# Attention scores as pairs of 64-row matmuls, with VectorE's and ScalarE's orders changed around them

## Chip, cores and metric

One core of one Trainium2 chip runs the whole program. The metric is the device time of one execution in microseconds (us); lower is better. The time before is 668.56 us, the median of 3 runs.

## What is computed

The reference takes `x` (4 x 1024 tokens of width 256) and a context of 77 keys for each of the 4 batches. It adds a cross attention and then a mixture-of-experts layer, each behind a layer norm. The change lies in the attention alone, of which this is the core:

```python
q, k, v = _proj(query, Wq, bq), _proj(key, Wk, bk), _proj(value, Wv, bv)   # 16 heads of 16 channels
scores = jnp.einsum('bhqd,bhkd->bhqk', q, k) / np.sqrt(DK)
scores = jnp.where(m == 0, jnp.float32(-1000000000.0), scores)
p = jax.nn.softmax(scores, axis=-1)
x = jnp.einsum('bhqk,bhkd->bhqd', p, v)
return jnp.einsum('bsd,ed->bse', x, Wo) + bo
```

Everything is in float32. The kernel gets this precision from a high and a low part of each operand: a product is three matmuls, high by high, high by low and low by high (`PASSES`).

## The kernel before

The 4096 tokens form eight groups of 512, and a group has four tiles of 128 tokens (t = 0 to 3). The attention stage is a software pipeline of steps s = -1 to 7, written out by hand for each of the engines. In step s the engines compute the attention of group s, the output projection, second norm and gate of group s - 1, and the first norm and the queries of group s + 1. A shared projection, the routed experts and the final sums follow the stage.

**Keys.** `kbd` holds the keys of a batch as block-diagonal matrices: for each half of the heads (8 heads x 16 channels = 128 rows) 8 x 77 = 616 columns, where a head's 77 columns are nonzero only in the 16 rows of its channels. One matmul of 128 rows thus gives the scores of several heads, and most of what it multiplies is zero.

**Scores** (`scores`; its matmuls go through the helper `product`, so the profile has them at L1360, `ps<-kbd,qT`). The 1232 columns of a tile lie in three PSUM banks of 6, 6 and 4 heads. There are four products, 462 columns into bank 0, 154 and 308 into bank 1, 308 into bank 2, so 12 matmuls a tile. Each bank waits until the softmax of the tile before has subtracted from it (`sub_done`), and its last matmul tells VectorE (`s_done`).

**Softmax** (VectorE, L1002 and L1009). `top(j)` takes the maximum of bank j for each head, `below(j)` subtracts it and writes `prob`. The order is top 0, top 1, below 0, top 2, below 1, below 2. ScalarE then takes the exponential of the whole tile (`exp_tile`, L699).

**Transposes and values.** TensorE transposes `prob` in three parts of 4, 4 and 2 chunks (`probs_T`, L1426), ScalarE takes each part out of PSUM (`probT_tile`, L707), and `probs_V` (L1437) multiplies with the values. VectorE divides by the sum (`norm`, L1026 and L1030).

**Order in a step.** Each engine runs its list in order and waits where something is missing.
- TensorE: scores 0, transposes of `attn` of the group before (L1353), scores 1, output projection (L1360, `wo_sb`), transposes of tile 0, scores 2, values 0, tile 1, transposes of `xn2` (L1353), scores 3, transposes of tile 2 parts 0 and 1, gate logits (L1480), transposes of `xn` (L1353), tile 2 part 2, values 2, tile 3 parts 0 and 1, first half of the queries (L1360, `wq_sb`), ranks, tile 3 part 2, second half, values 3.
- VectorE: softmax 0, low part of `attnT` (L925), softmax 1, `x1` and its statistics, norm 0, softmax 2, statistics of the next `xa` (L909), norm 1, low part of `x2T`, softmax 3, routing, low part of `xnT`, norm 2, routing weights and positions, low part of `qT`, norm 3.
- ScalarE: high part of `attnT` (L733), exp 0, then the parts of tiles 0 and 1 with exp 1 between them and four pairs of scaled rows (`scale_rows`, L725, from step 2 on) spread over them, `xn2` (L714), exp 2, high part of `x2T`, `xn` of the next group (L714), tile 2 parts 0 and 1, gate logits out (`gate_out`, L738), tile 2 part 2, high part of `xnT`, exp 3, `etop_exp`, tile 3, high part of `qT`.

The gate logits and the transposes of `xn` share a PSUM bank, so these transposes wait for `gate_out`.

Of the kernel before, what the change touches and what calls it, by code (L numbers as in the profile page):

```python
# [14 lines left out]
P = 128  # L15
B, S, D = 4, 1024, 256
SK = 77
H, DK = 16, 16
# [5 lines left out]
GB_B = S // GT  # L24
TT = GT // P
DC = D // P
IC = I2 // P
HH = H // DC
# [23 lines left out]

HI, LO = 0, 1
PASSES = ((HI, HI), (HI, LO), (LO, HI))


def chunk_head(c):
# [32 lines left out]
def xattn_ffn_kernel(nc, x, ctxT, mask, mask_rows, wq, wk, wv, wo, bq, bk, bv, bo, gate, w13, w2, b13, b2,  # L90
# [7 lines left out]
    with ExitStack() as ctx:  # L98
# [6 lines left out]
        def event(name, per=1):  # L105
            return Event(sem(name), per)
# [13 lines left out]
        kbd = sb1("kbd", [P, B, 2, DC, HH * SK], F32R)  # L120
# [125 lines left out]
        def sb3(name, shape, dt=F32):  # L246
# [52 lines left out]
        xnT_done, xnT_hi, xnT_lo, q_done, q_hi, q_lo = (event(n, DC) for n in (  # L299
            "xnT_done", "xnT_hi", "xnT_lo", "q_done", "q_hi", "q_lo"))  # L300
        s_done, mx_done = event("s_done", 3 * TT), event("mx_done", 3 * TT)
        sub_done = event("sub_done", 3 * TT)
        exp_done, pv_done, rs_done, norm_done = (event(n, TT) for n in (
            "exp_done", "pv_done", "rs_done", "norm_done"))
# [384 lines left out]
        def _(act):  # L689
# [7 lines left out]
            def exp_tile(s, t):  # L697
                sub_done.wait(act, s, 3 * t + 2)
                nc.scalar.activation(prob[:, t % 2, 0:HK], prob[:, t % 2, 0:HK], ACT.Exp).then_inc(exp_done.sem, 1)  # L699

            def probT_tile(s, t, parts=(0, 1, 2)):
                for j in parts:
                    pt_done.wait(act, s, 3 * t + j)
                    if j == 0:
                        pv_done.wait(act, s, t - 1)
                    n = min(4, NCH - 4 * j)
                    nc.scalar.activation(probT[:, 4 * j:4 * j + n, :],  # L707
                                         PTB[(3 * t + j) % 2][:, 0:n * P].rearrange("p (c t) -> p c t", t=P),
                                         ACT.Copy).then_inc(pt_ev.sem, 1)
# [8 lines left out]
            def scale_rows(g, tiles):  # L718

                if tiles[0] == 0:  # L720
                    w_ok.wait(act, g)
                    scat.wait(act, g - 2)
                for t in tiles:
                    for k in range(2):
                        last = nc.scalar.activation(scaled[:, g % 2, k * TT + t, 0:D], xn2[:, t, :], ACT.Copy,  # L725
                                                    scale=wtop[:, t, k:k + 1])
                if tiles[-1] == TT - 1:
                    last.then_inc(scaled_ok.sem, 1)
# [38 lines left out]
            def step(s, ffn, att, front):  # L767
                if ffn:
                    high(s - 1, attnT, GB, aT_done, aT_hi)
                behind = ffn and not (isinstance(s, int) and s == 1)  # L770
                if att:
                    exp_tile(s, 0)
                    if behind:
                        scale_rows(s - 2, (0,))
                    probT_tile(s, 0, (0,))
                    if behind:
                        scale_rows(s - 2, (1,))
                    probT_tile(s, 0, (1, 2))
                    exp_tile(s, 1)
                    if behind:  # L780
                        scale_rows(s - 2, (2,))
                    probT_tile(s, 1, (0,))
                    if behind:
                        scale_rows(s - 2, (3,))
                    probT_tile(s, 1, (1, 2))
                if ffn:
                    x2T_done.wait(act, s - 2)
                    scaled_ok.wait(act, s - 2)
                    normalise(s - 1, x1, rs2, nm2, ln2_nm, xn2, xn2_ok)
                if att:  # L790
                    exp_tile(s, 2)
                if ffn:
                    x2t_out.wait(act, s - 2)
                    gate_done.wait(act, s - 2)
                    high(s - 1, x2T, GB, x2T_done, x2T_hi)
                if front:
                    xnT_done.wait(act, s)
                    normalise(s + 1, xa, rs1, nm1, ln1_nm, xn, xn_ok)
                if isinstance(s, int) and s == -1:
                    weights_high()  # L800
                if att:
                    probT_tile(s, 2, (0, 1))
                if ffn:
                    gate_out(s - 1)
                if att:
                    probT_tile(s, 2, (2,))
                if front:
                    q_done.wait(act, s)
                    high(s + 1, xnT, GB, xnT_done, xnT_hi)
                if att:  # L810
                    exp_tile(s, 3)
                if ffn:
                    etop_exp(s - 1)
                if att:
                    probT_tile(s, 3)
                if front:
                    s_done.wait(act, s)
                    if isinstance(s, int) and s == -1:
                        act.wait_ge(s_bias, 16 * 4)
                    for c in range(DC):  # L820
                        q_done.wait(act, s + 1, c)
                        nc.scalar.activation(qT[:, HI, c, :], GB[c][:, :], ACT.Identity,
                                             bias=bq_sb[:, c:c + 1]).then_inc(q_hi.sem, 1)
# [74 lines left out]
        def _(dve):  # L898
# [96 lines left out]
            def softmax(s, t):  # L995
                pr = prob[:, t % 2, 0:HK].rearrange("p (h k) -> p h k", k=SK)

                def top(j):
                    h0, h1 = BANK_HEADS[j]
                    sub_done.wait(dve, s, 3 * (t - 1) + j)  # L1000
                    s_done.wait(dve, s, 3 * t + j)
                    nc.vector.reduce_max(mx[:, h0:h1],  # L1002
                                         SB[j][:, 0:(h1 - h0) * SK].rearrange("p (h k) -> p h k", k=SK),
                                         axis=AX).then_inc(mx_done.sem, 1)

                def below(j):
                    h0, h1 = BANK_HEADS[j]
                    mx_done.wait(dve, s, 3 * t + j)
                    nc.vector.tensor_tensor(pr[:, h0:h1, :],  # L1009
                                            SB[j][:, 0:(h1 - h0) * SK].rearrange("p (h k) -> p h k", k=SK),  # L1010
                                            mx[:, h0:h1].unsqueeze(2).broadcast_to([P, h1 - h0, SK]),
                                            ALU.subtract).then_inc(sub_done.sem, 1)

                top(0)
                top(1)
                pt_done.wait(dve, s, 3 * (t - 2) + 2)
                below(0)
                top(2)
                below(1)
                below(2)  # L1020

            def norm(s, t):
# [326 lines left out]
        def _(pe):  # L1349
# [42 lines left out]
            def scores(s, t):  # L1392
                if t == 0:
                    q_lo.wait(pe, s)
                if isinstance(s, int) and s < GB_B * 2 and s % GB_B == 0 and t == 0:
                    pe.wait_ge(s_kbd, 1 if s == 0 else B)
                b = bass.ds(s // GB_B, 1)

                def score(o, half, c0, c1):
                    return product(o, lambda hl: qT[:, hl, half, t * P:(t + 1) * P],  # L1400
                                   lambda hl: kbd[:, b, hl, half, c0:c1].rearrange("p a n -> p (a n)"))

                if isinstance(s, int) and s == 0 and t == 0:
                    pe.wait_ge(s_vaug, B)
                n0, n1 = 6 * SK, HH * SK
                sub_done.wait(pe, s, 3 * (t - 1))
                score(SB[0][:, 0:n0], 0, 0, n0).then_inc(s_done.sem, 1)
                sub_done.wait(pe, s, 3 * (t - 1) + 1)
                score(SB[1][:, 0:n1 - n0], 0, n0, n1)
                score(SB[1][:, n1 - n0:n0], 1, 0, 2 * n0 - n1).then_inc(s_done.sem, 1)  # L1410
                sub_done.wait(pe, s, 3 * (t - 1) + 2)
                score(SB[2][:, 0:2 * (n1 - n0)], 1, 2 * n0 - n1, n1).then_inc(s_done.sem, 1)

            def probs_T(s, t, parts):

# [70 lines left out]
            def step(s, ffn, att, front):  # L1486
# [28 lines left out]
                if ffn:  # L1515
                    gate_logits(g)
                elif att:
                    pick_values(3, GB)
                if front:
                    xn_ok.wait(pe, s + 1)  # L1520
                    if ffn:
                        lgs_ok.wait(pe, g)
                    elif att:
                        pe.wait_ge(s_vblk, B)
                    transpose4(xn, GB, xnT_done)
                if att:
                    probs_T(s, 2, (2,))
                    probs_V(s, 2)
                    probs_T(s, 3, (0, 1))
                def q_half(c):  # L1530
# [216 lines left out]
```

## Time and profile before

| | us |
|---|---|
| median of 3 runs (668.32 to 668.81) | 668.56 |
| the profiled execution | 665.46 |
| its span, first to last instruction | 663.3 |
| attention stage, steps 0 to 7 | about 28 to 302 |
| one step in the middle of the stage | 34.56 |
| TensorE busy in this step | 32.46 |
| VectorE busy in this step | 27.51 |
| ScalarE busy in this step | 21.95 |

A busy engine of this profile is one that has an instruction in flight, and matmuls overlap, so TensorE's share is not its share of the peak. [...]

### The profile page before, as it was taken

What the parts mean: (1) busy time and instruction counts of PE and PEld (TensorE: products, weight loads), DVE (VectorE), ACT (ScalarE), POOL (GpSimd) and SP (SyncE); (2) the same over time, 40 slices, a digit from 0 to 9 for tenths busy, and PEclk for the clock granted to TensorE, in tenths of its full rate; (3) what the DMA queues carried; (4) which work ended last, traced back from release to release, by engine and by line L of the source; (5) the groups of instructions that cost most, each with busy time, mean ns of one, the idle gap of its engine ahead of it and who ended that gap; (6) DMA issues with size and microseconds to landing.
All of it is one profiled execution on the core that took longest, in us unless ns stands there. A gap on an engine that the chain in (4) does not pass through costs nothing.

```text
span 663.3 us, 13550 instructions
## 1 busy us (share of the span) xinstructions
PE 607.2 (92%) x4000; PEld 537.8 (81%) x4000; DVE 488.9 (74%) x1180; ACT 309.6 (47%) x631; POOL 225.2 (34%) x337
## 2 busy tenths in 40 slices
PE   5799999999999999996889989999999999999994
PEld 3599888888889888895778777888888888878884
DVE  4975878787777878773557667788888788856665
ACT  2244556657575748474664343334344333422221
POOL 3019020716152525361328302444444444430000
PEclk9798999999999899997989989999999999999999
DMA  7101222423232313156696775333333333338984
GB/s 258 32 2 32 65 96 64 148 77 141 84 129 85 131 55 124 56 161 221 225 351 214 277 258 201 100 98 105 105 100 96 98 112 98 97 125 283 318 285 147
DMA packets 58793, 93.74 MB, mean 141 GB/s; under 512 B 5768, under 2 KB 48008, under 8 KB 56424
## 3 DMA queue, kind: packets, MB, share of 16 engines
q1 hardware_dynamic: 50784, 72.55, 33.5%
q0 software_dynamic: 7136, 19.96, 8.3%
q8 instruction: 33, 0.54, 0.4%
q10 hardware_dynamic: 808, 0.42, 0.3%
q14 instruction: 32, 0.26, 0.1%
HBM read 54.09 MB, written 38.83 MB: 140 GB/s over the span
## 4 chain that ended last, share of the span: by engine, by line
PE 48%; DVE 16%; DMA 14%; ACT 9%; issue 8%; POOL 3%; SPq 1%; DVEq 0%; POOLq 0%; ACTq 0%
PE ps L1360 33%; PE ps L1437 6%; DMA ys_scratch<-ye,yidx 6%; DMA xs<-xs_scratch 4%; PE ps L1426 3%; DVE prob L1009 3%; DMA w_raw<-in_w 2%; ACT xn L714 2%; DVE st L909 2%; DVE mx L1002 2%; PE ps L1634 1%; PE ps L1353 1%; PE ps L1386 1%; DVE attnT L925 1%; DVE gf L1216 1%
## 5 line engine op out<-in xcount | busy, mean ns | idle before, releaser
L1360 PE MATMUL ps<-we_sb,xsT 128*128 x426 | 110.4, 394 | 0.0
L680 POOL DMA_INDIRECT ys_scratch<-ye,yidx x71 | 69.6, 980 | 110.0 <-DMA ys_scratch<-ye,yidx 81.5
L1360 PE MATMUL ps<-x2t_sb,sw_sb 128*128 (+1 forms) x384 | 96.8, 403 | 4.8 <-DMA x2t_sb<-x2t_scratch 4.8
L1360 PEld LDWEIGHTS ps<-x2t_sb,sw_sb 128*128 128x128 f32 x384 | 72.7, 196 | 19.1 <-issue 5.0
L1360 PEld LDWEIGHTS ps<-we_sb,xsT 128*128 128x128 f32 x426 | 75.2, 188 | 12.4
L1437 PE MATMUL ps<-vblk,probT 128*128 128x102 f32 x640 | 79.6, 280 | 0.0
L1437 PEld LDWEIGHTS ps<-vblk,probT 128*128 128x128 f32 x640 | 77.6, 197 | 1.4
L872 ACT ACTIVATE hT<-ps 128x256 fp32r<-128x256 f32 x71 | 27.3, 384 | 106.1 <-PE ps L1657 106.1
L707 ACT ACTIVATE probT<-ps 128x512 f32<-128x512 f32 (+1 forms) x96 | 47.3, 520 | 62.0 <-PE ps L1426 61.8
L624 POOL DMA_INDIRECT xs_scratch<-scaled,posi x64 | 66.5, 1039 | 23.7 <-issue 16.8
L1360 PE MATMUL ps<-kbd,qT 128*128 128x308 f32 (+2 forms) x384 | 68.4, 324 | 1.4 <-DVE prob L1009 0.9
L1360 PE MATMUL ps<-we_sb,hT 128*128 x426 | 68.4, 296 | 0.3 <-DVE hT L1287 0.3
L1281 DVE TENSOR_TENSOR hb<-ps,b_sb 128x512 f32<-128x512 f32 x71 | 49.1, 692 | 25.3 <-PE ps L1360 25.3
L592 POOL TENSOR_SCALAR ve<-mv 128x4 f32<-128x4 f32 x16 | 3.6, 227 | 182.8 <-DVE mv L914 182.7
L1360 PEld LDWEIGHTS ps<-sw_sb,gs 128*128 128x128 f32 x384 | 51.1, 197 | 14.5 <-DVE gs L1221 7.9
L1360 PE MATMUL ps<-sw_sb,gs 128*128 128x256 f32 x384 | 53.8, 291 | 9.9 <-DVE gs L1221 9.8
L1360 PEld LDWEIGHTS ps<-kbd,qT 128*128 128x128 f32 x384 | 55.9, 190 | 8.3 <-DVE prob L1009 6.5
L1360 PEld LDWEIGHTS ps<-we_sb,hT 128*128 128x128 f32 x426 | 55.3, 189 | 0.5 <-issue 0.5
L1002 DVE TENSOR_REDUCE mx<-ps 128x6 f32<-128x462 f32 (+1 forms) x96 | 53.3, 575 | 1.3 <-PE ps L1360 0.3
L1009 DVE TENSOR_TENSOR prob<-ps,mx 128x462 f32<-128x462 f32 (+1 forms) x96 | 52.5, 573 | 0.0
L1426 PE MATMUL ps<-cst,prob 128*128 128x128 f32 x320 | 46.9, 277 | 3.8 <-ACT probT L707 2.0
L1216 DVE TENSOR_TENSOR gf<-ga,ps 128x512 f32<-128x512 f32 x32 | 21.9, 683 | 35.0 <-ACT ga L833 35.0
(154 smaller groups left out, 1032.5 us busy)
## 6 DMA issues: line engine op xcount, KB each, us to landing
xs<-xs_scratch SPq DMA_DIRECT2D x71, 130.0 KB, 2.1
x2t_scratch<-x2T SPq DMA_DIRECT2D x8, 1024.0 KB
x2t_sb<-x2t_scratch SPq DMA_DIRECT2D x8, 1024.0 KB
xa<-in_x SPq DMA_DIRECT2D x8, 512.0 KB, 4.0
xr<-in_x SPq DMA_DIRECT2D x8, 512.0 KB, 4.8
x_scratch<-x SPq DMA_DIRECT2D x8, 512.0 KB, 3.2
x_sb<-x_scratch SPq DMA_DIRECT2D x8, 512.0 KB, 5.6
w_raw<-in_w SPq DMA_DIRECT2D x8, 512.0 KB, 4.4
```

Source lines behind the costliest of these rows:

```text
L624: pool.indirect_dma_start(xs_d, bass.IndirectOffsetOnAxis(posi[:, i:i + 1], 0), scaled[:, g % 2, i, :], None,).then_inc(scat.sem, 16)
L680: pool.indirect_dma_start(ys_d, bass.IndirectOffsetOnAxis(yidx[:, j:j + 1], 0), ye[:, j, :], None).then_inc(y_out[j].sem, 16)
L707: nc.scalar.activation(probT[:, 4 * j:4 * j + n, :], PTB[(3 * t + j) % 2][:, 0:n * P].rearrange("p (c t) -> p c t", t=P), ACT.Copy).then_i ...
L714: last = nc.scalar.activation(dst[:, t, :], src[:, t, :], ACT.Identity, bias=nm[:, t:t + 1], scale=rs[:, t:t + 1])
L872: nc.scalar.activation(hT[:, (j + 1) % 2, HI], ps[4 + (j + 1) % 2][:, 0:HID].rearrange("p (c t) -> p c t", t=P), ACT.Copy).then_inc(hT_hi. ...
L1002: nc.vector.reduce_max(mx[:, h0:h1], SB[j][:, 0:(h1 - h0) * SK].rearrange("p (h k) -> p h k", k=SK), axis=AX).then_inc(mx_done.sem, 1)
L1009: nc.vector.tensor_tensor(pr[:, h0:h1, :], SB[j][:, 0:(h1 - h0) * SK].rearrange("p (h k) -> p h k", k=SK), mx[:, h0:h1].unsqueeze(2).broad ...
L1216: nc.vector.tensor_tensor(gf[:, i % 2, :], ga[:, i % 2, :], ps[2 * (i % 2) + 1][:, :], ALU.mult).then_inc(gf_ok.sem, 1)
L1281: nc.vector.tensor_tensor(hb[:, j, :], ps[2 + j % 2][:, :], b13_sb[:, e, :].rearrange("p a n -> p (a n)"), ALU.add).then_inc(hb_ok.sem, 1)
L1360: ins = nc.tensor.matmul(o, lhsT(a), rhs(b), start=first and n == 0, stop=last and n == len(PASSES) - 1, **kw)
L1426: last = nc.tensor.transpose(PTB[(3 * t + j) % 2][:, (ch % 4) * P:(ch % 4 + 1) * P], prob[:, t % 2, ch * P:(ch + 1) * P], ident)
L1437: last = nc.tensor.matmul(PVB[:, c0:c0 + VN], probT[:, ch, :], vblk[:, b, ch, :].rearrange("p a n -> p (a n)"), start=(ch == 0), stop=(ch ...
```

## The change

- A tile's scores are 18 matmuls of 64 rows in nine pairs. One of a pair uses the upper 64 partitions of `qT` and `kbd`, the other the lower 64, and they write different banks. A matmul of 64 rows has 4 heads, so 308 columns, or 2 heads, 154 columns. The pairs are: bank 0 with bank 1 (308 columns, three passes), bank 0 with bank 2 (154), bank 1 with bank 2 (154).
- The heads' order in `Wq`, `bq`, `Wk` and `bk` is permuted on the host, so that the scores come out in the heads' own order.
- Before the third pair TensorE waits on a new semaphore, `low_done`, for its own second pair, because both write bank 2.
- The first pair now waits for the subtraction of bank 1 of the tile before, the second for that of bank 2.
- VectorE's order is top 0, top 1, below 0, below 1, top 2, below 2.
- ScalarE: the four pairs of scaled rows stand together behind exp 0; exp 3 stands between the gate logits and the last part of tile 2.
- TensorE: the transposes of tile 2 part 2 stand before those of `xn`.

```diff
+HALF_ROWS = P // 2
+SLOT_HEADS = (0, 1, 2, 3, 6, 7, 8, 9, 4, 5, 12, 13, 10, 11, 14, 15)
...
                     exp_tile(s, 0)
                     if behind:
-                        scale_rows(s - 2, (0,))
-                    probT_tile(s, 0, (0,))
-                    if behind:
-                        scale_rows(s - 2, (1,))
-                    probT_tile(s, 0, (1, 2))
+                        scale_rows(s - 2, (0, 1, 2, 3))
+                    probT_tile(s, 0)
                     exp_tile(s, 1)
-                    if behind:
-                        scale_rows(s - 2, (2,))
-                    probT_tile(s, 1, (0,))
-                    if behind:
-                        scale_rows(s - 2, (3,))
-                    probT_tile(s, 1, (1, 2))
+                    probT_tile(s, 1)
...
                 if att:
+                    exp_tile(s, 3)
                     probT_tile(s, 2, (2,))
                 if front:
                     q_done.wait(act, s)
                     high(s + 1, xnT, GB, xnT_done, xnT_hi)
-                if att:
-                    exp_tile(s, 3)
...
                 below(0)
+                below(1)
                 top(2)
-                below(1)
                 below(2)
...
-                def score(o, half, c0, c1):
-                    return product(o, lambda hl: qT[:, hl, half, t * P:(t + 1) * P],
-                                   lambda hl: kbd[:, b, hl, half, c0:c1].rearrange("p a n -> p (a n)"))
+                def score(bank, o0, rows, half, c0, n):
+
+                    r0 = rows * HALF_ROWS
+                    for m, (q, k) in enumerate(PASSES):
+                        yield nc.tensor.matmul(bank[:, o0:o0 + n], qT[r0:r0 + HALF_ROWS, q, half, t * P:(t + 1) * P],
+                                               kbd[r0:r0 + HALF_ROWS, b, k, half, c0:c0 + n],
+                                               start=m == 0, stop=m == len(PASSES) - 1)
+
+                def side_by_side(one, other):
+
+                    for done_one, done_other in zip(one, other):
+                        pass
+                    return done_one, done_other
...
-                n0, n1 = 6 * SK, HH * SK
-                sub_done.wait(pe, s, 3 * (t - 1))
-                score(SB[0][:, 0:n0], 0, 0, n0).then_inc(s_done.sem, 1)
+                n2, n4 = 2 * SK, 4 * SK
                 sub_done.wait(pe, s, 3 * (t - 1) + 1)
-                score(SB[1][:, 0:n1 - n0], 0, n0, n1)
-                score(SB[1][:, n1 - n0:n0], 1, 0, 2 * n0 - n1).then_inc(s_done.sem, 1)
+                side_by_side(score(SB[0], 0, 0, 0, 0, n4), score(SB[1], 0, 1, 0, n4, n4))
                 sub_done.wait(pe, s, 3 * (t - 1) + 2)
-                score(SB[2][:, 0:2 * (n1 - n0)], 1, 2 * n0 - n1, n1).then_inc(s_done.sem, 1)
+                done_a, done_low = side_by_side(score(SB[0], n4, 0, 1, 0, n2), score(SB[2], n2, 1, 1, n4 + n2, n2))
+                done_a.then_inc(s_done.sem, 1)
+                done_low.then_inc(low_done.sem, 1)
+                low_done.wait(pe, s, t)
+                done_b, done_c = side_by_side(score(SB[1], n4, 1, 1, n4, n2), score(SB[2], 0, 0, 1, n2, n2))
+                done_b.then_inc(s_done.sem, 1)
+                done_c.then_inc(s_done.sem, 1)
...
+                if att:
+                    probs_T(s, 2, (2,))
                 if front:
                     xn_ok.wait(pe, s + 1)
...
                     transpose4(xn, GB, xnT_done)
                 if att:
-                    probs_T(s, 2, (2,))
                     probs_V(s, 2)
```

## Rows read from the trace of the kernel before

**Rows 1.** The page, part 1: busy time, share of the span, instructions

```profile
PE 607.2 (92%) x4000; PEld 537.8 (81%) x4000; DVE 488.9 (74%) x1180; ACT 309.6 (47%) x631; POOL 225.2 (34%) x337
```

**Rows 2.** Windows, steps 4 and 5: length, busy by engine, clock, DMA, GB/s

```profile
167.35:201.91 34.56, 32.46 (x252) 29.88 (x251) 27.51 (x82) 21.95 (x42) 13.83 (x21) 1.00 0.32 108
201.91:237.55 35.64, 33.89 (x252) 31.48 (x251) 27.51 (x82) 21.96 (x42) 14.15 (x21) 0.95 0.32 107
```

**Rows 3.** The chain that ended last, step 4: start us, us, what

```profile
167.57 1.85 PE ps L1360 x12
...
172.84 3.10 PE ps L1360 x24
...
176.81 1.82 PE ps L1360 x12
178.63 0.22 PE ps L1426 x2
...
181.10 0.27 DVE rsum L1026
...
190.58 0.96 ACT probT L707 x2
...
191.79 1.06 PE ps L1353 x8
192.86 0.23 PE ps L1426 x2
...
195.60 0.04 issue
...
196.74 1.40 PE ps L1360 x6
...
202.13 1.86 PE ps L1360 x12
```

**Rows 4.** Timeline, step 4, waits of TensorE: start, us, instruction, idle before

```profile
191.79 1.06 PE L1353 MATMUL ps<-cst,xn 128*128 128x128 f32 x8 [0.63 <-ACT lgs L738]
...
195.64 0.86 PEld L1426 LDWEIGHTS ps<-cst,prob 128*128 128x128 f32 x8 [0.52 <-ACT prob L699]
```

**Rows 5.** Timeline of step 4, the weight loads of the gate logits

```profile
189.21 1.86 PEld L1480 LDWEIGHTS ps<-gate_sb,x2T 128*128 128x128 f32 x16
```

**Rows 6.** Groups by shape, step 4: busy us, mean ns of one

```profile
L1360 PE MATMUL ps<-kbd,qT 128*128 128x154 f32 x12 | 1.9, 272 | 0.0
```

**Rows 7.** Timeline of step 4, TensorE: the scores of tile 0

```profile
167.35 2.06 PE L1360 MATMUL ps<-kbd,qT 128*128 128x462 f32 x12
```

**Rows 8.** Timeline, step 4, VectorE: softmax of tile 0, second maximum on

```profile
169.09 0.64 DVE L1002 TENSOR_REDUCE mx<-ps 128x6 f32<-128x462 f32 x1
...
170.19 0.47 DVE L1002 TENSOR_REDUCE mx<-ps 128x4 f32<-128x308 f32 x1
170.57 1.01 DVE L1009 TENSOR_TENSOR prob<-ps,mx 128x462 f32<-128x462 f32 x2
```

**Rows 9.** Timeline, step 4, ScalarE: scaled rows, tile 0's first probT

```profile
172.76 0.89 ACT L725 ACTIVATE scaled<-xn,wtop 128x256 f32<-128x256 f32 x2
176.41 0.60 ACT L707 ACTIVATE probT<-ps 128x512 f32<-128x512 f32 x1 [2.76 <-PE ps L1426]
```

**Rows 10.** Timeline, step 4: last subtractions, gate logits out, last probT part

```profile
190.50 1.01 DVE L1009 TENSOR_TENSOR prob<-ps,mx 128x462 f32<-128x462 f32 x2
...
191.44 0.21 ACT L738 ACTIVATE lgs<-ps 128x64 f32<-128x64 f32 x1
...
193.11 0.38 ACT L707 ACTIVATE probT<-ps 128x256 f32<-128x256 f32 x1 [1.47 <-PE ps L1426]
```

**Rows 11.** Timeline of step 0, TensorE: the transposes of xn

```profile
52.89 1.64 PE L1353 MATMUL ps<-cst,xn 128*128 128x128 f32 x8 [0.87 <-DVE vblk L988]
```

**Rows 12.** Timeline, step 7, ScalarE: last scaled rows and xn2

```profile
286.63 0.90 ACT L725 ACTIVATE scaled<-xn,wtop 128x256 f32<-128x256 f32 x2
...
288.17 2.07 ACT L714 ACTIVATE xn<-x,nm,rs 128x256 f32<-128x256 f32 x4
```

**Rows 13.** Windows, in step 5: columns as in rows 2

```profile
227.30:230.70 3.40, 3.40 (x19) 3.40 (x18) 2.33 (x10) 2.59 (x5) 2.55 (x3) 0.50 0.56 199
```

More of the change, by code:

```diff
@@ L301, in xattn_ffn_kernel @@
         s_done, mx_done = event("s_done", 3 * TT), event("mx_done", 3 * TT)
+        low_done = event("low_done", TT)
         sub_done = event("sub_done", 3 * TT)
@@ L1396, in scores @@
                     pe.wait_ge(s_kbd, 1 if s == 0 else B)
-                b = bass.ds(s // GB_B, 1)
-                def score(o, half, c0, c1):
-                    return product(o, lambda hl: qT[:, hl, half, t * P:(t + 1) * P],
-                                   lambda hl: kbd[:, b, hl, half, c0:c1].rearrange("p a n -> p (a n)"))
-                if isinstance(s, int) and s == 0 and t == 0:
+                b = s // GB_B
+                def score(bank, o0, rows, half, c0, n):
[8 more added lines that the diff above has]
+                    return done_one, done_other
+                if s == 0 and t == 0:
                     pe.wait_ge(s_vaug, B)
-                n0, n1 = 6 * SK, HH * SK
-                sub_done.wait(pe, s, 3 * (t - 1))
-                score(SB[0][:, 0:n0], 0, 0, n0).then_inc(s_done.sem, 1)
+                n2, n4 = 2 * SK, 4 * SK
                 sub_done.wait(pe, s, 3 * (t - 1) + 1)
-                score(SB[1][:, 0:n1 - n0], 0, n0, n1)
-                score(SB[1][:, n1 - n0:n0], 1, 0, 2 * n0 - n1).then_inc(s_done.sem, 1)
+                side_by_side(score(SB[0], 0, 0, 0, 0, n4), score(SB[1], 0, 1, 0, n4, n4))
                 sub_done.wait(pe, s, 3 * (t - 1) + 2)
-                score(SB[2][:, 0:2 * (n1 - n0)], 1, 2 * n0 - n1, n1).then_inc(s_done.sem, 1)
+                done_a, done_low = side_by_side(score(SB[0], n4, 0, 1, 0, n2), score(SB[2], n2, 1, 1, n4 + n2, n2))
[5 more added lines that the diff above has]
+                done_c.then_inc(s_done.sem, 1)
             def probs_T(s, t, parts):
@@ L1720 @@
     consts[:, C_TAILID:C_TAILID + 2 * E] = 2 * TOK + np.arange(2 * E) * P + row[:, None]
+    by_slot = np.concatenate([np.arange(h * DK, (h + 1) * DK) for h in SLOT_HEADS])
+    for name in ("Wq", "bq", "Wk", "bk"):
+        a[name] = a[name][by_slot]
     ctx = a["ctx_1024"].reshape(B, SK, DC, P).transpose(3, 2, 0, 1)
```

## Prediction, made before the changed kernel ran

> **What bounds the kernel now.** I read the page first: TensorE is busy 92% of the span [rows 1]. The change touches only the attention stage, so I cut that stage into its eight steps. Step 4 (of 0 to 7) takes 34.56 us, with TensorE busy for 32.46 of it at a full clock; step 5 takes 35.64, at a mean clock of 0.95 [rows 2]. A busy 94% would say "TensorE bounds it", but the chain through step 4 [rows 3] says something finer. Four legs follow each other:
> - From the first score matmul on the chain (167.57) to the output projection (172.84): 5.27 us. It runs over VectorE: softmax of tile 0, then the low part of attnT.
> - From 172.84 to the end of tile 0's probability-by-value product (181.08): 8.24 us, all TensorE: projection, transposes, the scores of tile 2 (1.82 us), product.
> - From 181.08 to the transposes of xn (191.79): 10.71 us, VectorE (norm, softmax of tile 2, statistics), GpSimd, ScalarE. TensorE has less work than that here and waits: 0.63 us in front of the xn transposes alone [rows 4].
> - From 191.79 to the next step's scores (202.13): 10.34 us, TensorE, broken by ScalarE's last exp [rows 3, 4].
>
> So of the four score sets of a step only tile 2's lies wholly on the chain; tile 0's counts up to its bank 1, tile 1's stands beside VectorE, tile 3's is in the third leg's slack.
>
> **Change part by part: the score set.** Rates first. Six matmuls of 512 columns take 1.40 us, 0.233 each; 24 of 256 columns take 3.10 us, 0.129 each [rows 3]. The straight line through both gives 0.150 for 308 columns and 0.213 for 462. For few columns another thing holds: 16 weight loads of 128 columns take 1.86 us, 0.111 a load (less the last one's tail), whether 96 or 8 columns follow [rows 5]. So 154 columns cost 0.111. The set before is 3 x (0.213 + 0.111 + 0.150 + 0.150) = 1.87 us; the chain has 1.85. The line holds.
>
> After: 18 matmuls as nine pairs. If the two of a pair stand beside each other, loads included, a set is 3 x (0.150 + 0.111 + 0.111) = 1.12 us. Between the second and third pair the new wait on low_done stands (both halves write bank 2): a matmul of 154 columns lives 0.272 us [rows 6] where its successor would have begun after 0.111, so 0.16; waking takes 0.04, the gap ahead of the transposes at 195.64 [rows 3]; the first load is no longer covered, 0.11. Together 0.3. Queued behind it on TensorE are the third pair and all that follows. Set: 1.42, a saving of 0.43.
>
> Before does not show what changing between 128 and 64 rows costs, twice a set. From below: no gap where kinds of matmul change (the chain passes from scores to transposes with no idle piece, 176.81 + 1.82 = 178.63) [rows 3], so 0. A gain is excluded, since the work is the same. From above: the array empties first, one matmul's life, 0.27 [rows 6]. I take 0.05, near the rows, which show kinds changing, and keep 0.27 for a rival.
>
> **Leg 1.** VectorE's second maximum begins 1.74 us after the set's first matmul, at 169.09 after 167.35 [rows 7, 8]; it waits for bank 1. After, bank 1 is complete with the third pair: second pair's last start at 0.67, over at 0.94, third pair at 0.98, its last one over at 0.98 + 0.11 + 0.22 + 0.27 = 1.58, and before 3 x (0.213 + 0.111 + 0.150) - 0.15 + 0.30 = 1.57. Equal: no gain, but the change of rows counts, +0.05.
> Subtracting bank 1 ahead of bank 2's maximum puts that maximum directly before the subtraction that needs it. Today the 308-wide maximum passes on after 0.38 (170.19 to 170.57); as a dependency it costs its full 0.47 and about 0.03 to wake: +0.12 [rows 8]. Tile 1's first pair now needs bank 1's subtraction (before, bank 0's), about 0.55 later; its set then ends some 3.6 us after the second maximum, and the projection begins 3.75 + 0.12 after it [rows 3, 8]. It still fits, with 0.2 to spare; if a set is over 0.2 longer than that, the projection is late. Leg 1: +0.17.
>
> **Leg 2.** -0.43 + 2 x 0.05 = -0.33. ScalarE's eight scaled rows now stand in one block behind exp 0. Two stand there already, 0.89 us with the tail of the second, so one each 0.40; six more are 2.4 us, and ScalarE is idle 2.76 us there [rows 9]. They cost nothing; had the cover gone, probT and the product behind it would be late by the excess.
>
> **Leg 3.** Softmax of tile 2 has the same exposed maximum: +0.12. Tile 3's shorter scores buy nothing.
>
> **Leg 4.** The last transposes of tile 2 (0.23) move ahead of the xn transposes. They need probT part 0, out at about 191.1 (half of the 0.96 us pair at 190.58), and TensorE waits until 191.79 [rows 3]: free, so 0.22 leaves the leg. exp 3 moves ahead of the last probT part: its input is ready at 191.51, ScalarE is free at 191.65, so it ends at 192.9 in place of 195.6, in a hole of 1.47 us that ScalarE has there [rows 10]. The wait of 0.52 in front of tile 3's transposes goes [rows 4]. The high part of xnT moves by nothing, because exp 3 fills the hole exactly (193.1 either way). What is late next: q_half, for which the low part of xnT is ready about 195.3, half a us in time. Leg 4: -0.74.
>
> **Sum.** 0.17 - 0.33 + 0.12 - 0.74 = -0.78 us for each of steps 1 to 6: -4.7. Step 0 has no scaled rows and no wait for exp 3; there VectorE's vblk releases the xn transposes [rows 11], so both exposed maxima count: 0.17 - 0.33 + 0.24 - 0.22 = -0.14. Step 7 has no leg 4; there two scaled rows (0.90) stand between probT parts ahead of xn2 [rows 12]; they move away, and the last probT part ends at about 287.55 instead of 288.2, -0.65: 0.17 - 0.33 - 0.65 = -0.81. Behind step 7 a store and a load of x2T follow, which shift along. Together -5.6. It was made on the profiled execution (665.46 us, span 663.3); as a difference I put it on the median of the runs, 668.56: 662.9. Under 0.2% (1.3 us) a measurement can't tell from no change.
>
> **Rivals.** (a) Slower: the pair doesn't share its weight loads. Every load of 64 rows still holds the path for the 0.111 us of its 128 columns [rows 5], and there are 18 in place of 12. [...] A set is 18 x 0.111 + 0.3 = 2.3: leg 2 +0.45; bank 1 at 2.35, leg 1 +0.76 + 0.12; the projection waits for tile 1's set, +0.43; +0.12 - 0.74. That is +1.14 a step, six times, with +1.35 in step 0 and +1.1 in step 7: +9.3, 677.9. It decides as soon as a matmul of a pair takes over about 0.08. [...]
> (b) No change: the array empties at each change of rows, 0.27 instead of 0.05, at three places of a step's chain: 8 x 3 x 0.22 = +5.3, 668.2. [...] By the rows at 176.81 and 178.63 a change of kind without one of tile height drains nothing [rows 3].
> (c) The clock: TensorE's idle grows from 2.1 to about 4.2 us a step (four sets 0.73 shorter, the step 0.78). [...] A fall in all of steps 1 to 7 in place of one: +6.5, 669.4. [...]
>
> **Numbers.** Forecast 0.60 (own range 659.5 to 666.5, by 0 to 0.2 for the change of rows); (b) 0.14; (a) 0.18, anywhere from 670 if loads share in part to 680; (c) 0.08, half of it beyond the bound. Faster 0.60, same 0.17, slower 0.23. Range 659.5 to 676: out are the worst of (a) and 0.04 below.
>
> **What would show it.** Right: a set's 18 matmuls in about 1.4 us; tile 3's transposes without a wait for exp; the 308-wide subtraction 0.5 after its maximum; the projection not later than 5.5 us into a step. Wrong: starts 0.11 apart within a set (a), a gap of 0.2 where the scores end (b), a clock under 1.00 in most steps (c), or a wait of the projection on tile 1's scores.

## The result, and the profile after

The changed kernel takes 681.02 us (678.03 to 682.57), the kernel before 668.44 in the same comparison: a ratio of 1.0186, interval 1.0148 to 1.0224. It is slower, where I had forecast faster, and lies outside the range.

The page after, busy time by engine and TensorE's granted clock in 40 slices of the span, in tenths of its full speed, so that 1.00 in the windows is a full clock and 0.50 half of it:

```profile
PE 613.6 (91%) x4192; PEld 537.9 (80%) x4192; DVE 491.3 (73%) x1180; ACT 310.6 (46%) x631; POOL 225.2 (33%) x337
...
PEclk9879889888899989889898989999999999999999
```

The clock row of the kernel before:

```profile
PEclk9798999999999899997989989999999999999999
```

TensorE's share fell by a point against [rows 1], and its busy time grew by 6 us although the scores need less of it. The clock row says why: the first half of the span, the attention stage, is full of 8s, where the row of before has mostly 9s. Three steps by windows, the columns as in [rows 2]:

```profile
103.52:138.76 35.24, 32.58 (x275) 29.07 (x275) 27.81 (x82) 22.18 (x42) 13.85 (x20) 0.95 0.31 102
138.76:175.90 37.14, 34.23 (x275) 30.89 (x275) 27.90 (x82) 22.18 (x42) 13.83 (x20) 0.91 0.29 102
...
213.13:250.35 37.22, 34.33 (x275) 30.99 (x274) 27.80 (x82) 22.03 (x42) 13.84 (x20) 0.91 0.29 100
```

A mean clock of 0.95 was one stretch at half clock in [rows 2], 3.40 us at 0.50 [rows 13]; 0.91 is two. Of the seven steps 0 to 6, steps 2 and 6 take 35.2 us, four take 37.1 to 37.2 and step 0 takes 38.5. Before, step 4 took 34.56, and step 0, with one such stretch of its own, 35.88. Where the two stretches lie in step 3 (starting 138.76), by windows:

```profile
140.90:144.30 3.40, 2.24 (x23) 1.55 (x21) 3.37 (x8) 2.22 (x3) 0.00 (x0) 1.00 0.00 0
144.30:147.70 3.40, 3.40 (x17) 3.32 (x16) 3.33 (x8) 3.29 (x9) 0.00 (x0) 0.50 0.00 0
161.40:164.80 3.40, 2.43 (x21) 2.07 (x20) 3.12 (x7) 3.26 (x8) 2.87 (x5) 1.00 0.78 308
164.80:168.20 3.40, 3.37 (x16) 3.40 (x17) 3.08 (x19) 2.52 (x5) 2.34 (x3) 0.50 0.61 197
```

Both times TensorE is busy for only 2.2 to 2.4 of 3.4 us, and right behind that the granted clock is 0.50, just when TensorE has a solid run of matmuls. The waits that made the gaps, in TensorE's timeline:

```profile
142.29 0.69 PE L1399 MATMUL ps<-kbd,qT 64*128 64x308 f32 x6 [0.87 <-DVE prob L1005]
...
164.15 0.44 PE L1435 MATMUL ps<-cst,prob 128*128 128x128 f32 x2 [0.76 <-ACT probT L712]
```

And the chain through the step, where a piece starts when the one before it ends (144.40 + 4.54 = 148.94), to be held against [rows 3]:

```profile
143.19 0.61 PE ps L1399 x6
...
143.84 0.56 PE ps L1399 x6
144.40 4.54 PE ps L1356 x24
148.94 0.88 PE ps L1435 x8
149.82 0.96 PE ps L1399 x10
150.78 0.04 issue
150.82 0.56 PE ps L1399 x6
151.39 0.37 PE ps L1435 x2
...
164.83 1.94 PE ps L1349 x8
166.77 2.95 PE ps L1446 x20
169.72 0.87 PE ps L1435 x8
```

The projection takes 4.54 us instead of 3.10, the transposes of xn, all of them at a granted 0.50, 1.94 instead of 1.06. But the parts that I had worked out are there too: tile 2's scores are 0.96 + 0.04 + 0.56 = 1.56 instead of 1.82, and tile 3's transposes at 169.72 follow without a wait for exp 3.

The pairs do stand beside each other, loads included. Loads of tile 2's set in step 2:

```profile
112.96 0.83 PEld L1399 LDWEIGHTS ps<-kbd,qT 64*128 64x128 f32 x12 [0.17 <-issue]
114.04 0.41 PEld L1399 LDWEIGHTS ps<-kbd,qT 64*128 64x128 f32 x6 [0.24 <-PE ps L1399]
```

Twelve loads start and end within 0.83 us; one after the other, at the 0.111 of [rows 5], they would need 1.3. Rival (a) is out.

**Two theories.** Clock theory: the change leaves TensorE idle in two places of a step, ahead of tile 1's scores (VectorE) and ahead of the transposes of xn (ScalarE); behind such a gap the clock falls, and the solid matmuls there are paid at a granted 0.50. Waits theory: the new waits (low_done, the later subtraction, the change of rows) cost the time by themselves, and the clock is a side effect.

### The profile page after: what moved, and what is told of

The parts are those of the page before. It is cut to its first block, busy times and chain, and to the rows that moved or that the text cites. A ratio compares the mean times of both kernels' runs of the same rounds, so it can differ in the third digit from the quotient of the medians.

```text
span 675.9 us, 13934 instructions
## 1 busy us (share of the span) xinstructions
PE 613.6 (91%) x4192; PEld 537.9 (80%) x4192; DVE 491.3 (73%) x1180; ACT 310.6 (46%) x631; POOL 225.2 (33%) x337
## 4 chain that ended last, share of the span: by engine, by line
PE 51%; DVE 17%; DMA 12%; issue 9%; ACT 7%; POOL 2%; SPq 1%; DVEq 0%; POOLq 0%; ACTq 0%
PE ps L1356 30%; PE ps L1446 8%; DMA ys_scratch<-ye,yidx 5%; PE ps L1399 5%; PE ps L1435 3%; DVE prob L1005 3%; DVE mx L998 3%; DMA xs<-xs_scratch 2%; ACT xn L719 2%; DVE st L905 2%; PE ps L1349 2%; DMA w_raw<-in_w 2%; PE ps L1644 1%; DVE gf L1212 1%; ACT we_sb L770 1%
## 5 line engine op out<-in xcount | busy, mean ns | idle before, releaser
L1356 PEld LDWEIGHTS ps<-x2t_sb,sw_sb 128*128 128x128 f32 x384 | 73.1, 197 | 19.6 <-issue 5.3
L1446 PE MATMUL ps<-vblk,probT 128*128 128x102 f32 x640 | 81.7, 286 | 0.1
L1446 PEld LDWEIGHTS ps<-vblk,probT 128*128 128x128 f32 x640 | 80.7, 205 | 0.9 <-ACT probT L712 0.3
L1399 PE MATMUL ps<-kbd,qT 64*128 64x154 f32 (+1 forms) x576 | 53.3, 305 | 12.8 <-DVE prob L1005 9.3
L1399 PEld LDWEIGHTS ps<-kbd,qT 64*128 64x128 f32 x576 | 41.2, 191 | 25.4 <-DVE prob L1005 13.4
L1435 PE MATMUL ps<-cst,prob 128*128 128x128 f32 x320 | 48.7, 284 | 6.5 <-ACT probT L712 6.5
```

The source lines that it names most:

```text
L1356: ins = nc.tensor.matmul(o, lhsT(a), rhs(b), start=first and n == 0, stop=last and n == len(PASSES) - 1, **kw)
L1399: yield nc.tensor.matmul(bank[:, o0:o0 + n], qT[r0:r0 + HALF_ROWS, q, half, t * P:(t + 1) * P], kbd[r0:r0 + HALF_ROWS, b, k, half, c0:c0 + n],
L1435: last = nc.tensor.transpose(PTB[(3 * t + j) % 2][:, (ch % 4) * P:(ch % 4 + 1) * P], prob[:, t % 2, ch * P:(ch + 1) * P], ident)
L1446: last = nc.tensor.matmul(PVB[:, c0:c0 + VN], probT[:, ch, :], vblk[:, b, ch, :].rearrange("p a n -> p (a n)"), start=(ch == 0), stop=(ch ...
```

## Experiments

All ratios are to the kernel before on the same chip: 666.64 us in runs 1, 3, 4 and 7, 666.91 in runs 2, 5, 6 and 9, 667.42 in run 8. Legs are counted here from the first score matmul of a step, the first projection matmul, the first division of tile 0 and the first transpose of xn, so that kernels can be compared; before they are 5.50, 8.17, 10.69 and 10.11 us, 34.5 together, in a step at a full clock.

**1. Fill the gaps.** Unused matmuls go where TensorE idles, from step 1 on:

```diff
+            def fill(bank, n):
+                for _ in range(n):
+                    nc.tensor.matmul(bank[:, :], wq_sb[:, HI, 0, 0:P], wq_sb[:, HI, :, :].rearrange("p c n -> p (c n)"),
+                                     start=True, stop=True)
...
                     attn_T(g, s)
+                    fill(PTB[0], 5)
...
                     gate_logits(g)
+                    fill(GB[1], 4)
```

> The changed kernel with idle TensorE time filled from step 1 on: five matmuls of 512 columns into a free bank between the transposes of attn and the scores of tile 1, four more between the gate logits and the last transposes of tile 2. Their results are used by nobody, and no wait is changed. [...] Waits theory (the new waits on low_done, on bank 1's and bank 2's subtraction, and the change of rows cost the time): adding matmuls gains nothing, 679 to 684.

Measured: 665.86 us (664.35 to 671.12), ratio 0.999, interval 0.9957 to 1.0023. By the clock theory I had expected 663 to 667. By the ratios, 1.0186 and 0.999, more work made the kernel 13 us faster. Steps 1 to 6 take 34.0 to 34.1 us with no fall at all. Step 0, which has no fillers, took 41.09 at a mean clock of 0.79. The waits theory is out: the waits are all still there.

**2. Step 0 too.** Seven more fillers in the wait between the scores of tile 0 and tile 1 of step 0:

```diff
                     fill(PTB[0], 5)
+                elif att:
+                    fill(GB[0], 7)
```

> The changed kernel with the fillers of the first such run and seven more in step 0, into a free bank between the scores of tile 0 and of tile 1, where TensorE sits for 2.1 us. Clock theory: step 0, which took 41 us with 17 us at a granted 0.50, falls to about 35.5 to 37; the time is 660 to 662, 0.990 to 0.993 of before. If step 0 is long for another reason: 665 to 666.

Measured: 661.10 us (655.78 to 662.69), ratio 0.9893, interval 0.9841 to 0.9945. Windows of the first run's step 0, and then of the second's:

```profile
28.26:69.35 41.09, 37.86 (x272) 34.94 (x272) 24.52 (x53) 14.90 (x24) 15.22 (x15) 0.79 0.05 14
```

```profile
27.96:62.22 34.26, 32.56 (x281) 29.28 (x281) 24.32 (x53) 14.79 (x24) 15.25 (x15) 1.00 0.06 17
...
96.21:130.21 34.00, 32.99 (x284) 29.21 (x284) 27.75 (x82) 22.03 (x42) 12.89 (x19) 1.00 0.30 102
```

The granted clock of whole executions agrees with these windows: it was 0.941 to 0.953 in the four of the changed kernel, and 0.985 to 0.988 in the four of this one. So at a full clock a step of the changed kernel takes 34.0 us, and the change as such is worth half a microsecond a step. Its chain through step 3:

```profile
130.28 0.96 PE ps L1399 x12
...
135.84 3.00 PE ps L1356 x24
138.84 0.87 PE ps L1435 x8
139.71 0.96 PE ps L1399 x12
...
140.72 0.56 PE ps L1399 x6
141.28 0.37 PE ps L1435 x2
...
143.90 0.27 DVE rsum L1022
...
154.72 1.07 PE ps L1349 x8
155.79 2.21 PE ps L1446 x20
158.00 0.87 PE ps L1435 x8
...
164.27 0.97 PE ps L1399 x12
```

**3. Idle time in the kernel before.** The opposite: nothing of the change, but less work in tile 1's scores.

```diff
-                                   lambda hl: kbd[:, b, hl, half, c0:c1].rearrange("p a n -> p (a n)"))
+                                   lambda hl: kbd[:, b, hl, half, c0:c1].rearrange("p a n -> p (a n)"),
+                                   passes=PASSES[:1] if t == 1 else PASSES)
```

> The kernel before, where the scores of tile 1 of each group are computed with the first of three passes alone (the low parts are left out), 4 matmuls in place of 12. Nothing waits longer, and tile 1's scores stand beside VectorE and not on the chain; TensorE only idles 1.2 us more there. [...] Waits theory: less work and no new wait, so 667 to 669, no more falls than before.

Measured: 674.85 us (670.55 to 680.01), ratio 1.0121, interval 1.0085 to 1.0158. By the clock theory I had expected 674 to 680, with a fall behind tile 1's scores in most steps. Windows of two steps and of the place where the clock falls, then the projection in the timeline:

```profile
101.53:136.07 34.54, 31.37 (x243) 28.86 (x243) 27.63 (x82) 21.96 (x42) 13.44 (x20) 1.00 0.32 104
136.07:173.24 37.17, 34.34 (x245) 31.97 (x243) 27.60 (x82) 21.95 (x42) 14.30 (x21) 0.91 0.30 104
...
139.00:142.40 3.40, 2.12 (x12) 1.50 (x12) 3.40 (x8) 2.73 (x5) 0.00 (x0) 0.99 0.00 0
142.40:145.80 3.40, 3.40 (x19) 3.40 (x18) 2.67 (x6) 0.00 (x0) 0.00 (x0) 0.50 0.02 5
```

```profile
141.57 4.62 PE L1360 MATMUL ps<-wo_sb,attnT 128*128 128x256 f32 x24 [0.79 <-DVE attnT L925]
```

Two thirds of one score set taken away, no wait and no 64-row matmul added, and the kernel is 8 us slower: a projection of 4.62 us behind the gap, where it takes 3.10 in [rows 3]. Of steps 1 to 6 two take 37.2 us (3 and 5), one 35.5. This shows the mechanism without the change. One part of the expectation missed: behind the gap in tile 1's scores the clock fell in steps 0, 3, 5 and 7 and not in most steps, and three more falls (steps 1, 3 and 5) lie behind the wait for xn, where nothing was taken away.

**4. The orders of ScalarE and TensorE alone**, in the kernel before:

```diff
-                        scale_rows(s - 2, (0,))
-                    probT_tile(s, 0, (0,))
...
+                        scale_rows(s - 2, (0, 1, 2, 3))
+                    probT_tile(s, 0)
...
+                    exp_tile(s, 3)
                     probT_tile(s, 2, (2,))
...
+                if att:
+                    probs_T(s, 2, (2,))
                 if front:
                     xn_ok.wait(pe, s + 1)
```

> The kernel before with only ScalarE's new order (the four pairs of scaled rows in one block, exp 3 ahead of tile 2's last part) and tile 2's last transposes ahead of those of xn. Scores and VectorE as before. Prediction's own terms: 0.74 us less in each of steps 1 to 6, 0.22 in step 0, 0.65 in step 7: 663 to 664. If instead the order itself does harm (the block of scaled rows late for probT), 669 or more. Clock theory: TensorE's idle time hardly grows here, so no more than one or two falls in the attention stage.

Measured: 661.38 us (658.30 to 665.04), ratio 0.9926, interval 0.9896 to 0.9957. That is 5.26 us less; the prediction's terms give 6 x 0.74 + 0.22 + 0.65 = 5.31. Leg 4 is 9.32, 0.79 less than before, and the other legs stay. That the sums agree to 0.05 is partly luck. Falls of the clock enter both times; step 0's term was too small (its leg 4 is 9.14, against 9.93 in run 6, whose TensorE and ScalarE have the old orders and whose step 0 has no fall either: -0.79, not -0.22); and step 7's -0.65 is not seen in both runs with these orders: from its first score matmul to the last product with the values it takes 29.86 us before, 29.37 here and 29.94 in run 5. Two of six steps had a fall in the wait for xn. Steps 3 and 4 by windows:

```profile
131.01:164.71 33.70, 32.19 (x252) 29.66 (x251) 27.36 (x82) 21.99 (x42) 13.84 (x20) 1.00 0.32 111
164.71:199.94 35.23, 33.71 (x251) 31.18 (x251) 27.36 (x82) 22.14 (x42) 14.81 (x21) 0.95 0.33 110
```

**5. The same with fillers** at that wait:

```diff
                     gate_logits(g)
+                    fill(GB[1], 3)
...
                     probs_T(s, 2, (2,))
+                if ffn and front:
+                    fill(GB[1], 1)
```

> The orders-only kernel (scores and VectorE as before) plus unused matmuls of 512 columns between the gate logits and the transposes of xn, three ahead of tile 2's last part and one behind it, from step 1 on. Clock theory: the two falls that the orders-only profile had in the wait for xn go, every step takes 33.7 us, and the time is 2 to 4 us under that kernel's 661.4: 657 to 660, 0.985 to 0.990 of before. If these falls are chance and not that idle time: 661 and as many falls.

Measured: 658.61 us (657.51 to 660.53), ratio 0.9883, interval 0.9859 to 0.9906. The interval still overlaps that of run 4, so the time alone does not separate the two kernels; the profile does, in one execution each: steps 1 to 6 take 33.7 to 33.8 us, none falls.

```profile
163.19:196.89 33.70, 32.99 (x256) 30.22 (x255) 27.40 (x82) 21.98 (x42) 13.88 (x20) 1.00 0.33 111
```

**6. VectorE's order alone**, in the kernel before:

```diff
                 below(0)
+                below(1)
                 top(2)
-                below(1)
                 below(2)
```

> The kernel before with only VectorE's order of the change: bank 1 is subtracted ahead of bank 2's maximum. By the exposed maximum of 0.12 us in the softmax of tiles 0 and 2: leg 1 and leg 3 each 0.12 to 0.13 longer, about 0.25 a step, +2.0 us over eight steps, 1.003 of before. Rival (the earlier subtraction pays off by letting TensorE start sooner): faster than before by up to 1 us.

Measured: 668.79 us (666.10 to 671.64), ratio 1.0035, interval 1.0012 to 1.0058: 1.9 us more. Legs 1 and 3 are 5.63 and 10.82, 0.13 longer each, and a step 34.74:

```profile
98.88:133.62 34.74, 32.17 (x252) 29.89 (x251) 27.97 (x82) 21.96 (x42) 13.44 (x20) 1.00 0.30 103
```

**7. The pairs alone**: the changed kernel with the three engines' orders of the kernel before.

```diff
                 below(0)
-                below(1)
                 top(2)
+                below(1)
                 below(2)
...
-                        scale_rows(s - 2, (0, 1, 2, 3))
+                        scale_rows(s - 2, (0,))
...
-                    exp_tile(s, 3)
                     probT_tile(s, 2, (2,))
...
-                if att:
-                    probs_T(s, 2, (2,))
                 if front:
```

> The changed kernel with VectorE's, ScalarE's and TensorE's orders of the kernel before: only the scores are in pairs of 64 rows. Clock theory: the falls stay, one or two a step, at 1 to 1.5 us each, and the gain of the orders in the last leg is missing: 678 to 686. Orders theory (the moved subtraction and exp cause the loss): back to 666 to 669.

Measured: 674.64 us (673.09 to 675.67), ratio 1.0109, interval 1.0064 to 1.0154. Between the two expectations: the pairs alone lose, but there are fewer falls than I had said (steps 3, 5 and 7 in the profile, and step 0 with 39.25 us). At a full clock a step is as long as before, 34.5 to 34.6, with legs of 5.50, 8.05 to 8.16, 10.70 and 10.26; where both gaps fall it is 37.23:

```profile
101.67:136.29 34.62, 31.03 (x275) 27.93 (x275) 27.63 (x82) 21.95 (x42) 13.61 (x20) 1.00 0.32 104
206.39:243.62 37.23, 33.98 (x275) 31.03 (x274) 27.61 (x82) 21.95 (x42) 14.02 (x21) 0.91 0.30 103
```

Here stands what is odd at first: the orders gain 0.7% in the kernel before and lose about another 5 us on top of the pairs (ratios 1.0109 and 1.0186, whose intervals overlap a little). My reading is that they shorten TensorE's list ahead of xn, where the gap is what counts; no run isolates this.

**8. One gap at a time**: the fillers of run 2 without those at the wait for xn, and the fillers of run 1 without those ahead of tile 1.

```diff
                     attn_T(g, s)
+                    fill(PTB[0], 5)
+                elif att:
+                    fill(GB[0], 7)
```

> The changed kernel with fillers only ahead of tile 1's scores (five a step, seven in step 0), none at the wait for xn. Clock theory, one fall for each gap: leg 2 (projection to the end of values 0) is 8.07 us in every step, leg 4 keeps its falls at up to 1.6 us in each of steps 1 to 6: 664 to 671, and the half-clock stretches all lie behind the wait for xn. If one cause makes both falls (the clock simply follows the step's total work): leg 2 stays at 9.6 in some steps.

```diff
                     gate_logits(g)
+                    fill(GB[1], 4)
```

> The changed kernel with fillers only at the wait for xn (four a step from step 1 on). Clock theory: leg 4 is 9.5 us in every step, leg 2 keeps its 1.6 us in most steps, step 0 stays long (38 us or more): 669 to 678.

Measured: first gap filled 662.60 us (656.50 to 667.79), ratio 0.9946, interval 0.9905 to 0.9987; second gap filled 668.56 us (663.78 to 673.22), ratio 1.0010, interval 0.9972 to 1.0047. The step of each profile in which the open gap fell:

```profile
62.09:97.51 35.42, 33.64 (x279) 30.01 (x278) 27.73 (x82) 18.99 (x34) 8.33 (x12) 0.95 0.23 75
```

```profile
170.15:205.67 35.52, 33.44 (x280) 29.89 (x279) 27.98 (x82) 22.03 (x42) 13.88 (x21) 0.95 0.31 105
```

Leg 2 is 8.07 throughout in the first, leg 4 9.5 throughout in the second, as expected. Both times lie a little under the expected ranges, and one fall for each gap is not what these profiles show: with one gap filled, the other fell once in steps 1 to 6, not in most of them. But the first profile is of the fastest of its ten executions (656.50 us at a mean clock of 0.986). Their clocks lie between 0.976 and 0.988, against 0.985 to 0.988 in run 2; an estimate from clock and span gives the usual one two or three stretches of 3.4 us at half clock more than run 2, and the worst about four. So filling one gap takes away many of the falls at the other, how many varies from execution to execution, and one fall at the open gap in each of steps 1 to 6 would be more than this estimate allows. In the second run a large part of the loss is step 0, 40.2 us. Why the two gaps pull each other down is not settled by these runs.

**9. Pairs, both engines' orders and fillers, with VectorE's order of before**:

```diff
                 below(0)
-                below(1)
                 top(2)
+                below(1)
                 below(2)
```

> As the run with fillers in step 0 too, and VectorE's order of the kernel before. Leg 1 is 5.50 and leg 3 10.70 again, 0.25 less a step, 33.75 us a step: 2 us under that run, 658 to 660. This is the most that the pairs with the other orders can give at a full clock; if the pairs themselves are worth something, it is below the orders-only kernel with fillers, else not.

Measured: 656.76 us (655.38 to 660.52), ratio 0.9863, interval 0.9825 to 0.9902. Legs 5.49, 8.07, 10.69 and 9.48, a step 33.7. The time is a little under the expected range: the shorter steps account for 2 of the 4.3 us between this and run 2, and no run explains the rest; the two intervals overlap. With run 5 it is the best kernel here; their intervals overlap and their steps are equal, so on top of the orders the pairs are worth nothing that can be told.

## Why the prediction was wrong, point by point

- **The step that failed** is the pricing of idle time, at two places. In the first part I wrote that tile 1's scores stand "beside VectorE" and tile 3's in "slack", and under leg 3 that tile 3's shorter scores "buy nothing". Shorter scores there cost: with 8 of the 12 matmuls of tile 1's scores left out the clock fell behind them in four of eight steps, and the time rose from 666.64 to 674.85 us (run 3). And rival (c), which names this mechanism, had the right cause with the wrong size: one fall a step at the 1.08 us between the two steps of [rows 2], +6.5, a chance of 0.08. In the profile four steps of 1 to 6 had two falls and took 2.6 to 2.7 us more than [rows 2]'s 34.56, step 0 took 2.6 us more than its 35.88, and the kernel lost 681.02 - 661.10 = 19.9 us against run 2 (19.6 by the two ratios), in which nothing but the idle time is taken away.
- Two rows of the kernel before seemed to speak against (c), and I looked at single waits alone: waits like the 0.63 us ahead of the transposes of xn in step 4 [rows 4] stand in steps 2 to 6, 0.63 to 0.65 us ahead of those of xn2 and of xn, and of steps 4 and 5 one fell [rows 2]. What step 3 of the changed kernel shows is stretches with two short gaps each, 0.87 and 0.20 us in one and 0.76 and 0.24 in the other, and TensorE is busy for 2.24 and 2.43 of 3.40. The clock fell there behind single waits of at most 0.87 us.
- **The score set**: pairs beside each other, right. Forecast 1.42 plus two changes of rows of 0.05; the chain has 0.96 + 0.04 + 0.56 = 1.56, and the transposes behind it cost 0.37 instead of 0.22. So the saving of 0.33 in leg 2 is 0.26 - 0.15 = 0.11. The mis-sized term is the change of rows: about 0.15 behind this set, and about as much ahead of the next step's first set (leg 4 of run 7 is 10.26 against 10.11), between my 0 and 0.27. At a full clock this eats all that the pairs save: run 7's steps are no shorter than before. The cost is about half of a matmul's life of 0.27 [rows 6]. Rival (b) would have been nearer for this term, but its result, no change, is not what decided.
- **VectorE's order**: +0.12 at each of two places; +0.13 measured, alone.
- **Leg 1**: forecast +0.17, of which 0.05 for the change of rows. Counted as in the experiments it is 5.62 in run 2 against 5.50, +0.12, the exposed maximum alone: the change of rows comes ahead of the set's first matmul and so counts in leg 4.
- **Leg 4**: forecast -0.74. The orders alone give 9.32 against 10.11, -0.79; run 2 has 9.48, -0.63, so the change of rows ahead of the next scores takes 0.16 back.
- **The sum at a full clock**: forecast -0.78 a step. Run 2's legs of 5.62, 8.07, 10.82 and 9.48 make +0.12 - 0.10 + 0.13 - 0.63 = -0.48, a step of 33.99 against 34.47 to 34.49 in steps 1, 2, 3 and 6 of the kernel before ([rows 2]'s step 4, with 34.56, has a projection about 0.1 longer). The direction was right for the work on the chain, and the result had its sign from the clock.

## What to carry to other kernels

Time that was taken from TensorE off the chain was not free to leave here: 8 score matmuls less in each group's tile 1 made the kernel before 8 us slower (run 3). So look at what follows the new gap, and if it is a solid run of matmuls on the chain, price a stretch at half clock there: here 3.40 us at 0.50 [rows 13], and 1.0 to 1.6 us for each. Look at short gaps that lie close together, not only at the longest wait; ahead of one stretch of step 3 they were 0.87 and 0.20 us. And test a suspected clock loss by adding work: here useless matmuls in the gaps took 681.02 us to 661.10, so that was it, and the same run gives what the change is worth without the loss, half a microsecond a step.

## What was not expected of the hardware

- Nine unused matmuls of 512 columns a step (seven in step 0) took about 20 us off the time, 681.02 to 661.10.
- Filling one of two gaps took away many of the falls in the other. The profiles, of one execution each, have 12 stretches at half clock in steps 0 to 7 with neither filled, one with the first filled (in the fastest of ten executions), two with the second, one of these 13.7 us long in step 0, which has no filler there.
- Loads of 64 rows into the two halves of the array overlap: 12 in 0.83 us, where one after the other, at the 0.111 of [rows 5], they would need 1.3.
